# Decoder of two layers: attention operands loaded stack by stack with a semaphore each, and the residual's bias added one step ahead

## The diff under test

The twelve loads of a group of heads are issued in another order: first the three parts of the first stack of keys, the three of the first stack of queries, then those of the second stacks; before, all six of the queries came first and then all six of the keys. Each stack pair has a semaphore of its own. The first score matmul waits for the first one only; the transposed scores wait for the second. In the output projections Pool adds the bias for step s + 2 at the start of step s, where before it added that for step s + 1; the first is done ahead of the loop. The short attention has the same edits as the long one.

```diff
+            if res is not None:
+                add_bias(0, 0)
+
             def step(it, s, front, back):
-                if front and res is not None:
-                    add_bias(it, s + 1)
+                if front and res is not None and not (isinstance(it, int) and 2 * it + s + 2 >= steps):
+                    add_bias(it, s + 2)
                 if front and chain:
...
-        qk_loaded = [r.event(f"qk_loaded{u}", 16 * 12) for u in range(GB)]
+        qk_loaded = [[r.event(f"qk_loaded{u}{s}", 16 * 6) for s in range(2)] for u in range(GB)]
...
-                    for which, (src, dst, row) in enumerate(((q, Q[u], g), (k, K[u], gk))):
-                        order = ((0, 0, 1), (1, 0, 2)) if which == 0 else ((0, 1, 0), (1, 2, 0))
-                        for s in range(2):
+                    for s in range(2):
+                        for src, dst, row, order in ((k, K[u], gk, ((0, 1, 0), (1, 2, 0))), (q, Q[u], g, ((0, 0, 1), (1, 0, 2)))):
                             for j in range(3):
                                 part = src[order[s][j]]
                                 sp.dma_start(dst[s][32 * j:32 * j + 32, :, :],
                                              part[bass.ds(row * 128, 128), :].rearrange("(h p) t -> p h t", p=32)
-                                             ).then_inc(qk_loaded[u].sem, 16)
+                                             ).then_inc(qk_loaded[u][s].sem, 16)
...
                 if n % 2 == 0 and j == 0:
-                    e = qk_loaded[u]
+                    e = qk_loaded[u][0]
                     pe.wait_ge(e.sem, e.now(it, e.per + (e.per if n >= NP else 0)))
...
             def scores_T(it, n, j):
                 u, i, c = n // 2 % GB, j // 2, j % 2
                 h = 2 * (n % 2) + i
+                if n % 2 == 0 and j == 0:
+                    e = qk_loaded[u][1]
+                    pe.wait_ge(e.sem, e.now(it, e.per))
```

More of the change, by code:

```diff
@@ L1269, in _ @@
             sp.dma_start(ident[:, :], consts["ident"]).then_inc(fixed_loaded, 16)
-            for e in qk_loaded + v_loaded:
+            for e in sum(qk_loaded, []) + v_loaded:
                 sp.sem_inc(e.sem, e.per)
@@ L1596, in _ @@
                     sp.nop(nofuse=True)
-                    for which, (src, dst) in enumerate(((q, Q[u]), (k, K[u]))):
-                        order = ((0, 0, 1), (1, 0, 2)) if which == 0 else ((0, 1, 0), (1, 2, 0))
-                        for s in range(2):
+                    for s in range(2):
+                        for src, dst, order in ((k, K[u], ((0, 1, 0), (1, 2, 0))), (q, Q[u], ((0, 0, 1), (1, 0, 2)))):
                             for j in range(3):
@@ L1690, in scores_T @@
                 u = n // 2
+                if n % 2 == 0:
+                    e = qk_loaded[u][1]
+                    pe.wait_ge(e.sem, e.now(it, e.per))
                 pe.wait_ge(row_out.sem, row_out.at(it, n))
```

## What the kernel has to compute

```python
# cross-attention of layer 0 (750 keys); the attention over the past (2 x 1024 keys) has the same form
scores = jnp.einsum('nqhd,nkhd->nhqk', q, k) / jnp.sqrt(jnp.float32(EMBED))
attn = jax.nn.softmax(scores, axis=-1)
out = jnp.einsum('nhqk,nkhd->nqhd', attn, v).reshape(N, L, EMBED)
return out @ Wo.T + bo
...
# behind each attention: the residual, then
def _layernorm(x, axis=-1, eps=1e-05):
    m = jnp.mean(x, axis=axis, keepdims=True)
    v = jnp.var(x, axis=axis, keepdims=True)
    return (x - m) / jnp.sqrt(v + eps)
```

## Where the time went without the edit

| | |
|---|---|
| time, median of 3 | 6769.41 us |
| profiled execution, its own time | 6750.41 us |
| its span | 6747.6 us |
| TensorE (PE) busy | 5562.6 us, 82% of the span |
| VectorE (DVE) busy | 2679.4 us, 40% |
| ScalarE (ACT) busy | 1902.4 us, 28% |
| Pool busy | 1548.4 us, 23% |
| mean traffic of the DMA queues | 119 GB/s |

### Its profile

The page is one execution under the profiler, slowest core; times in us unless marked ns, Lnnn a source line. Parts: engine busy times, 40 slices in busy tenths (PEclk is TensorE's granted clock), DMA queues, the critical chain, the costliest instruction groups (busy, mean ns, idle before and its releaser), DMA issues. The chain is left out here.

```text
span 6747.6 us, 108860 instructions
## 1 busy us (share of the span) xinstructions
PE 5562.6 (82%) x32468; PEld 3883.4 (58%) x32468; DVE 2679.4 (40%) x5645; ACT 1902.4 (28%) x3796; POOL 1548.4 (23%) x2652
## 2 busy tenths in 40 slices
PE   9799565889739999976888799999998778965995
PEld 7566243555337777765556355555555766734774
DVE  1455443555211111124553356666655444721002
ACT  0354242343111011002341144444444222511110
POOL 1443232222230000012341122222222212522001
PEclk9899787888869999998869899999999889977998
DMA  3998364343222122124443455445553423523334
GB/s 104 247 266 217 121 192 116 96 105 95 85 69 95 66 92 88 63 91 126 113 115 115 108 120 121 117 115 118 120 121 93 127 82 91 136 78 114 142 141 144
DMA packets 746292, 804.06 MB, mean 119 GB/s; under 512 B 296220, under 2 KB 560928, under 8 KB 737952
## 3 DMA queue, kind: packets, MB, share of 16 engines
q1 hardware_dynamic: 665552, 608.29, 33.6%
q0 software_dynamic: 68832, 172.85, 8.9%
q10 hardware_dynamic: 11760, 21.11, 0.9%
HBM read 586.88 MB, written 214.91 MB: 119 GB/s over the span
## 5 line engine op out<-in xcount | busy, mean ns | idle before, releaser
L1486 DVE TENSOR_REDUCE rec_nmax<-rec_S 112x1 f32<-112x1024 f32 x512 | 627.1, 1225 | 550.3 <-PE rec_S L1375 550.3
L2407 PE MATMUL exp_ring<-exp_hT,exp_w 128*128 128x280 f32 x3072 | 731.8, 400 | 12.7 <-DVE exp_hT L2468 7.9
L2392 PE MATMUL exp_ring<-exp_xT,exp_w 128*128 128x280 f32 x3072 | 730.1, 400 | 4.5 <-DVE exp_o L2484 3.4
L2407 PEld LDWEIGHTS exp_ring<-exp_hT,exp_w 128*128 128x128 f32 x3072 | 581.2, 190 | 158.2 <-DVE exp_hT L2468 9.9
L2392 PEld LDWEIGHTS exp_ring<-exp_xT,exp_w 128*128 128x128 f32 x3072 | 583.8, 190 | 146.6 <-issue 4.5
L1446 ACT ACTIVATE rec_PT<-rec_ST 128x896 f32<-128x896 f32 x512 | 469.5, 917 | 556.8 <-PE rec_ST L1395 556.8
L1408 PE MATMUL rec_O<-rec_PT,rec_V 128*64 128x224 f32 x4096 | 516.4, 375 | 0.5 <-ACT rec_W L1456 0.5
L1394 PE MATMUL rec_ST<-rec_Q,rec_K 96*128 96x224 bf16 x2048 | 448.8, 265 | 0.0
L1395 PE MATMUL rec_ST<-rec_Q,rec_K 98*128 98x224 bf16 x2048 | 446.9, 264 | 0.0
L1375 PE MATMUL rec_S<-rec_K,rec_Q 96*112 96x512 bf16 x1024 | 341.3, 416 | 116.5 <-DMA rec_K<-scr_pk_h 110.4
L1486 DVE TENSOR_REDUCE xat_nmax<-xat_S 112x1 f32<-112x750 f32 x256 | 238.8, 933 | 301.9 <-PE xat_S L1375 300.6
(11 more groups left out here) (373 smaller groups left out, 9849.0 us busy)
## 6 DMA issues: line engine op xcount, KB each, us to landing
exp_w<-in_w SPq DMA_DIRECT2D x64, 1024.0 KB, 9.0
rec_K<-scr_pk_h SPq DMA_DIRECT2D x192, 256.0 KB, 4.6
exp_w<-in_fc SPq DMA_DIRECT2D x32, 1024.0 KB, 8.8
exp_w<-in_pj SPq DMA_DIRECT2D x32, 1024.0 KB, 13.0
rec_K<-scr_pk_m SPq DMA_DIRECT2D x128, 256.0 KB, 5.0
rec_rows<-scr_pv SPq DMA_DIRECT2D x64, 512.0 KB
xat_K<-scr_ck_h SPq DMA_DIRECT2D x96, 187.5 KB, 4.0
rec_K<-scr_pk_l SPq DMA_DIRECT2D x64, 256.0 KB, 6.0
```

The source lines that it names most:

```text
L1486: nc.vector.tensor_reduce(nmax[i][:, a:a + 1], S[:, :, 0:ncb], mybir.AxisListType.XY, ALU.max, negate=True).then_inc(max_done.sem, 1)
L2392: ins = nc.tensor.matmul(bank[:, :hc], w1s[:, c, f * 128:(f + 1) * 128], xT[:, c, s * hc:(s + 1) * hc], start=(c == 0), stop=(c == C - 1))
L2407: ins = nc.tensor.matmul(bank[:, :hc], w2s[:, f, c * 128:(c + 1) * 128], hT[:, f, s * hc:(s + 1) * hc], start=(f == 0), stop=(f == FC - 1))
```

## Expected

The prediction took TensorE to bound the long attentions, and Pool's late bias to hold up the output projections. 182 us from the loads and 58 from the bias made 240 off 6769: 6530 us, between 6480 and 6610.

## Measured

The edit saved 6.3% of the run time.

The kernel after takes 6339.65 us (median of 4 runs, 6335.3 to 6349.78) against 6770.9 us of the kernel before in the same runs: a ratio of 0.9365, 95% interval 0.9349 to 0.9381, that is 431 us less. The profiled execution took 6343.29 us.

What follows compares the result with a forecast made beforehand.

Steps and rivals of the forecast that it cites:

- The wait goes and nothing takes its place: Long attentions, first score matmul of each group: nearly all of the wait for loads (110.4 and 68.0 us) goes, unreplaced.
- 105 + 65 + 12 us: Waits for loads saved in the recursive attention, the cross-attention and the first short attention: 182 us in all.
- The third summand, 12 us: First short attention: 12 us gained from its 15.5 us wait for loads.
- TensorE without its pauses is granted less clock: Recursive attention, strongest way to the slower side: clock 0.80 for 0.96, 252 us more, kernel near 6780 us; slower 0.015.
- I take 58 us: Output projections with a residual: bias a step ahead gains TensorE's 62.0 us wait for VectorE's sum, less a few: 58 us.
- come back through a higher clock: Output projections: a few us regained by a higher clock, beside a few lost to waits on ScalarE's copies and Pool's stores.

## Looking back

### Why the prediction was right in direction and wrong in size

The forecast was 6530 us, in a range from 6480 to 6610; the kernel takes 6340. The gain is 431 us where 240 were counted.

**The main cause of the outcome.** TensorE, which bounds the two long attentions, no longer stands for their loads, and it gets its clock back with the pauses gone. With the change to the loads alone, and Pool's bias as before, the kernel took 6447.5 us against 6774.3, 327 us of the 431. The waits were 110.4 us in the recursive attention and 68.0 in the cross-attention; with the whole change the two stages became 155 and 141 us shorter, 296 in all, 118 more than the waits, and by the same 118 us (45 and 73) TensorE was busy less with the same matmuls. Extra matmuls that only filled the pauses of the kernel before, with the loads as late as ever, took 113 us off it (ratio 0.9839, 0.9817 to 0.9862) and raised the granted clock from 0.96 to 1.00 and from 0.86 to 0.99.

**"The wait goes and nothing takes its place": right.** After the change no wait for loads is left in either long attention, and VectorE's row maximum holds TensorE for 4 to 6 us per stage.

**"105 + 65 + 12 us" for the two long attentions and the first short one: the mechanism was right, the size was not.** This is the term that failed most: 182 us were counted, and the change to the loads alone brought 327. It priced each pause at its own length and the matmuls behind a pause at nothing; they cost 118 us in the two long attentions. The Trainium skill ("TensorE: Matmul & The Clock Gate", section "HAM oscillation — how this bites in real kernels") says that DMA waits between stretches of matmuls, when long enough, let the clock fall, so that the following matmuls start at half rate, and that the time spent so costs half of itself. The trace agrees: two score matmuls took 1.10 us in place of 0.64 soon after a pause of 2.05 us, at a granted clock of 0.53. By that rule a mean clock of 0.86 over the 635 us of the cross-attention is 178 us at half rate, an estimate of 89 us lost. Measured there were 67 us back from filled pauses, and 73 us beyond the wait from the change. The third summand, 12 us for the first short attention, was not borne out by its wait, which went from 15.5 to 19.3 us and differed between 6.6 and 18.9 us in kernels that load there as before. Its stage did get shorter, from 225 to 212 us between its first and last score matmul, with the granted clock at 0.87 in place of 0.75; no run takes that apart, and that it came near the 12 is luck.

**"TensorE without its pauses is granted less clock", named as the way to the slower side: the wrong sign.** The prediction saw that the clock may hang on the pauses and took it for a risk only. The trace of before was there to be read the other way: 0.96 in the stretch with 110.4 us of pauses, 1.00 in the windowed attention, whose waits for loads were 4.8 us.

**Which half of the loads' change matters: the split wait is enough, the order alone brings the larger part.** The prediction had the order and the split wait work together. With the wait split and the old order of the loads the ratio is 0.9538, with both 0.9534. With the new order and one wait for all twelve loads, and the bias a step ahead, the ratio is 0.9546 (6445 us), where the bias a step ahead alone has 0.9837: some 200 us. Issuing the large loads first brought the last landing about 1.3 us forward, and the pause that was left, 0.5 us a group in the recursive attention, hardly cost clock (0.99). What the split adds to the order is the rest up to 0.9365, some 105 us by the times and 120 by the ratios.

**"I take 58 us" for the projections: with the bias a step ahead alone 105 us were measured (ratio 0.9837).** The step that failed is to read the gain from TensorE's wait, 62.0 us, in stages that TensorE did not bound. There Pool's chain (bias, VectorE's sum and normalization, store of the result, its landing, stores of the logits, their landing, next bias) set the step, 15.4 us in the second of the three projections, and TensorE filled part of the gap with slow matmuls, so that its wait showed only the rest. With the bias out of the chain the step is 11.1 us, near TensorE's own 10.2. The 62.0 us of wait and the 33 us by which its matmuls in this line were busy less (210.7 to 178.0 us) come to 95, close to the 99 us (37, 31 and 31) by which the three stages are shorter in the traces. The "few" microseconds that were to "come back through a higher clock" are those 33, but only once the chain is open: extra matmuls in the gap, with the chain as it was, brought the mean of these matmuls from 712 to 603 ns and the kernel no gain (1.0011, 0.9993 to 1.0030). They also delayed each projection's first step by 5 to 6 us, so this run shows that the faster matmuls are worth little there, not that they are worth nothing.

**What stays open.** Of the 118 us beyond the waits the filled pauses gave 104; the other 14 were not taken apart. Nor was what the change to the loads gained outside the two long attentions: 23 us by the spans of the traces before and with that change alone (314 us less 292), 35 by the medians. Of the 23, 20 lie in the two short attentions (225 to 209 and 212 to 208 us).

### What to carry to other kernels

Where TensorE is the bound and stands for a microsecond or two in each round, price the pause at its length and at the clock it loses: look at the granted clock of the stretch, and if it is below 1, count that too. Wait only for the operands that the next instruction reads. Where it must wait for all of them, issue the large loads first, so that more is moving while the small ones are still being issued; once the wait was split, the order made no difference here. In a stage that a chain of other engines sets, neither the idle time of TensorE nor its clock gives the gain: take the length of the step, and compare it with the longest of the chains that remain.

### What the hardware showed that was not expected

- Pauses of 1.8 us (recursive) and 2.4 us (cross-attention) a group went with a clock of 0.96 and 0.86; pauses of 0.5 and 1.1 us (28.4 us over 53 waits, 33.4 over 30) with 0.99 and 0.97. The cost did not follow the length: beyond themselves, 68.0 us of pauses cost 73 us of slower matmuls in the cross-attention and 110.4 us cost 45 in the recursive one. There the 22 pauses that were followed by a fall of the clock were hardly longer (1.9 us in the mean) than the 41 that were not (1.7).
- Matmuls whose result nobody reads made the kernel 1.6% faster (6661.3 against 6774.3 us) when they stood in TensorE's pauses ahead of the long attentions' groups, and brought no gain in the projections, where Pool's chain set the step (ratio 1.0011).
- The same twelve loads, in another order, had all landed 1.3 us sooner (the median over the groups of either long attention). In one group of the recursive attention 79 GB/s moved in the first 2.9 us with the 56 KB loads in front, 159 GB/s with the 256 KB loads in front.
